# Projection ahead of the transposes of P in the attention turns

### What does this kernel compute?

```python
q = jnp.einsum('bse,hed->bhsd', x, Wq) + bq[None, :, None, :]
k = jnp.einsum('bse,hed->bhsd', x, Wk) + bk[None, :, None, :]
v = jnp.einsum('bse,hed->bhsd', x, Wv) + bv[None, :, None, :]
scores = jnp.einsum('bhsd,bhtd->bhst', q, k) / jnp.sqrt(jnp.float32(DH))
scores = jnp.where(causal[None, None, :, :], scores, -jnp.inf)
attn = jax.nn.softmax(scores, axis=-1)
out = jnp.einsum('bhst,bhtd->bhsd', attn, v)
out = out.transpose(0, 2, 1, 3).reshape(x.shape[0], seq_len, NUM_HEADS * DH)
return out @ Wo + bo
```

### What was edited?

In a step with a slot TensorE issues the projection (or the turning of V) between the P times V unit and the transposes of P; before, it came behind the transposes and, in step 2, behind the transpose of the inverse sums. The instruction lists of the other engines are as they were.

```diff
--- before.py
+++ after.py
@@ -1544,6 +1544,10 @@
                         if not behind and UNIT_OF[s] == 0:
                             pe.wait_ge(xT_ready, NT)
                         weigh_values(it, b, UNIT_OF[s])
+                    if next_turn and s in SLOT_OF:
+                        if SLOT_OF[s] == 0:
+                            pe.wait_ge(w_lo_ready, p + b + 1)
+                        project(it + 1, 1 - b, (SLOTS if behind else FIRST_SLOTS)[SLOT_OF[s]])
                     for k, t0, m in chunks[s]:
 
                         pe.wait_ge(turned_taken[k], it * FILLS + fills[s][k] - 1 + FREE)
@@ -1553,10 +1557,6 @@
                         tr.then_inc(turned[k], 1)
                     if behind and s == INVERT_AT:
                         turn_inverses(it - 1, 1 - b)
-                    if next_turn and s in SLOT_OF:
-                        if SLOT_OF[s] == 0:
-                            pe.wait_ge(w_lo_ready, p + b + 1)
-                        project(it + 1, 1 - b, (SLOTS if behind else FIRST_SLOTS)[SLOT_OF[s]])
                     if not behind and s in TILE_OF:
                         stage1_tile(TILE_OF[s])
                     if not next_turn and s in PREP_AT:
```

### Where does the old version spend its time?

How to read it: one execution, slowest core, us unless ns; L and a number is a source line. 1 busy time by engine, 2 the same in 40 slices (tenths; PEclk the granted TensorE clock), 3 DMA queues, 4 the chain that set the end, 5 groups by cost and what they waited for, 6 DMA issues and landing times.

```text
span 1359.6 us, 28612 instructions
## 1 busy us (share of the span) xinstructions
PE 1269.5 (93%) x9118; PEld 1143.2 (84%) x9118; DVE 1035.6 (76%) x2124; ACT 852.3 (63%) x1950; POOL 501.3 (37%) x537
## 2 busy tenths in 40 slices
PE   5899999999999999999889999999698999999997
PEld 3688888888888888888768888888697999999997
DVE  7677787777778777777767777777666888888878
ACT  4577777777777777777744454444334666666651
POOL 4546677656667765665011000001270000000035
PEclk9899999999999999999999999999698999999999
DMA  6301010011101001100431111101426667666745
GB/s 184 112 16 44 17 43 24 23 43 31 43 15 43 27 20 43 32 30 19 129 114 44 44 44 47 44 25 43 143 101 209 223 224 218 213 218 217 229 133 148
DMA packets 120267, 122.99 MB, mean 90 GB/s; under 512 B 20482, under 2 KB 109078, under 8 KB 120086
## 3 DMA queue, kind: packets, MB, share of 16 engines
q1 hardware_dynamic: 116374, 111.81, 26.6%
q0 software_dynamic: 3840, 10.49, 2.4%
HBM read 93.31 MB, written 28.97 MB: 90 GB/s over the span
## 4 chain that ended last, share of the span: by engine, by line
PE 76%; DVE 8%; ACT 7%; issue 3%; POOL 3%; DMA 2%; DVEq 0%; ACTq 0%; SPq 0%; POOLq 0%
PE sc L1619 11%; PE acc L1726 11%; PE acc L1522 11%; PE acc L1450 9%; PE sc L1503 8%; PE tp L1551 8%; PE acc L1575 4%; PE acc L1699 3%; POOL x_sorted L747 2%; PE sc L1604 2%; ACT arena L1221 2%; PE tp L1679 2%; ACT arena_r L1229 2%; DVE arena_r L852 1%; PE sc L1607 1%
## 5 line engine op out<-in xcount | busy, mean ns | idle before, releaser
L843 DVE TENSOR_REDUCE arena<-sc 128x1 f32<-128x128 f32 (+7 forms) x256 | 191.8, 749 | 73.7 <-PE sc L1506 73.6
L852 DVE TENSOR_TENSOR arena_r<-tp,arena_r 128x512 fp32r<-128x512 f32 (+3 forms) x384 | 201.1, 551 | 42.0 <-ACT arena_r L1229 36.6
L1221 ACT ACTIVATE arena<-sc,arena 128x128 f32<-128x128 f32 (+7 forms) x256 | 190.3, 743 | 29.7 <-DVE arena L843 29.7
L1229 ACT ACTIVATE arena_r<-tp 128x512 fp32r<-128x512 f32 (+3 forms) x384 | 176.5, 492 | 38.3 <-PE tp L1551 32.2
L1503 PE MATMUL sc<-arena_r 128*128 128x512 f32 (+3 forms) x768 | 195.3, 363 | 3.7 <-ACT arena L1221 3.7
L1366 ACT ACTIVATE arena<-sc,b1T 128x256 f32<-128x256 f32 x248 | 104.0, 471 | 148.1 <-PE sc L1619 137.7
L1726 PE MATMUL acc<-arena_r 128*128 128x256 f32 x1488 | 188.5, 287 | 8.7 <-DVE arena_r L1048 8.7
L1726 PEld LDWEIGHTS acc<-arena_r 128*128 128x128 f32 x1488 | 183.4, 195 | 8.8 <-issue 8.8
L1522 PE MATMUL acc<-arena_r 128*128 128x256 f32 (+1 forms) x1280 | 177.5, 286 | 14.0 <-DVE arena_r L852 7.9
L1551 PE MATMUL tp<-ident,arena 128*128 128x128 f32 x1152 | 177.7, 280 | 11.4 <-DVE arena_r L852 11.4
L1522 PEld LDWEIGHTS acc<-arena_r 128*128 128x128 f32 x1280 | 162.4, 192 | 18.1 <-DVE arena_r L852 9.2
(11 more groups left out here) (200 smaller groups left out, 2334.4 us busy)
## 6 DMA issues: line engine op xcount, KB each, us to landing
arena<-in_L_ffn_exp_w_dram SPq DMA_DIRECT2D x23, 1024.0 KB, 5.6
arena<-in_L_ffn_exp_w_dram SPq DMA_DIRECT2D x46, 512.0 KB, 3.8
x_sb<-row_inverses SPq DMA_DIRECT2D x32, 256.0 KB, 3.8
attention_out<-x_sb SPq DMA_DIRECT2D x16, 512.0 KB, 2.7
arena<-attention_out SPq DMA_DIRECT2D x16, 512.0 KB, 4.0
x_sorted<-zero_rows SPq DMA_DIRECT2D x46, 128.0 KB, 1.9
arena<-x_sorted SPq DMA_DIRECT2D x23, 256.0 KB, 3.6
y_sorted<-arena SPq DMA_DIRECT2D x23, 256.0 KB, 5.5
```

The costliest lines, as they stand in the source:

```text
L843: v.tensor_reduce(neg_max[:, s % 2:s % 2 + 1], sc[:, (s % 2) * 1024:(s % 2) * 1024 + n], AX.X, ALU.max, negate=True).then_inc(max_done, 1)
L852: v.tensor_tensor(probT_lo[h][:, t0:t0 + m, at], tp[k][:, 0:m * P].rearrange("p (a b) -> p a b", b=P), probT_hi[h][:, t0:t0 + m, at].bitca ...
L1221: act.activation(prob[s % 2][:, 0:n], sc[:, (s % 2) * 1024:(s % 2) * 1024 + n], ACT.Exp, bias=neg_max[:, s % 2:s % 2 + 1], accum_out=row_s ...
L1229: act.activation(probT_hi[h][:, t0:t0 + m, i % 2 * P:(i % 2 + 1) * P], tp[k][:, 0:m * P].rearrange("p (a b) -> p a b", b=P), ACT.Copy).the ...
```

### How long did it take before?

| | before |
|---|---|
| median of 3 runs | 1357.69 us (1356.84 to 1359.8) |
| the profiled execution's own time | 1361.29 us |
| its span in the trace | 1359.6 us |
| TensorE matmul busy | 1269.5 us (93%) |
| VectorE busy | 1035.6 us (76%) |
| ScalarE busy | 852.3 us (63%) |
| GpSimd busy | 501.3 us (37%) |
| one exponential (L1221), mean | 743 ns |
| one copy of transposes (L1229), mean | 492 ns |
| one matmul of the scores (L1503), mean | 363 ns |

### Did it help?

The edit cost 9.2% of the run time.

The changed kernel takes 1483.67 us (median of 4 runs, 1481.12 to 1486.12), the kernel before 1358.74 us on the same occasions: ratio 1.0918, 95% interval 1.0891 to 1.0946. It is 125 us slower.

The account below looks back on a forecast made before the run. TensorE was taken to set the pace in the attention stage, busy 72.14 of 75 us. New waits, late exponentials and swallowed idle time netted 5.8 x 15 = 87 us, giving 1445 us, 8 times in 10 within 1405 to 1475.

Parts of the forecast that it names:

- What could be gained: Transposes waiting for VectorE's low parts: at most 8.4 us in 500, and not even that, at a step without projection slot.
- The waits for the take: At second slots, TensorE waits for ScalarE's copies, exponential and take: 2.3 us at step 14, 1.5, 1.1 and 0.9 elsewhere.
- The delays behind the second slots: Later transposes delay the exponential of two steps on, about 0.3 us behind most second slots; set against idle time swallowed.
- The sum: Whole loop: net nearly 6 us in each of 15 turns with slots, 5.8 x 15 = 87 us.
- The strongest rival: Each step's transposes come later, delaying low parts, banks and exponentials, and this is the cost; posed with the experiments, no chance given.

### Why the prediction had the right cause and too small a loss

The change made the kernel 125 us slower (1358.74 to 1483.67 us); 87 us were predicted (1445 us, 1405 to 1475), so the time lies above the range.

**The main cause** is that the projection no longer hides ScalarE's work. Behind the transposes, its 1.45 us or so on TensorE ran while ScalarE copied them out, took the exponential and then took the projection. Ahead of the transposes it runs before that chain begins, and TensorE reaches the second slot of the pair with only one set of scores in between. It then waits for the take: 0.98 us at step 2, 1.12 at step 6, 1.32 at step 10, 2.17 at step 14, 5.6 us of the 8.3 us by which a turn grew. At steps 10 and 14 TensorE turns the very piece of V that is taken; at steps 2 and 6 it makes another piece and waits because there is one bank for both. A second bank there was not tried. With ScalarE's take moved ahead of copies and exponential and nothing else altered in the changed kernel, the waits for the take went or shrank to 0.3 us and the time fell from 1483.67 to 1419.05 us. The same move made to the kernel before cost 82 us (1361.03 to 1443.42), so it is no gain in itself. The Trainium skill, "PSUM — Partial Sum Buffer", section "Engine vs sequencer instructions", says that the queues of ScalarE, VectorE and GpSimd are strictly first in, first out. The trace agrees: in one turn the take starts only at 469.01 us, behind an exponential that runs from 467.92, though its projection had ended at 466.59.

Point by point:

- *What could be gained.* The forecast said that next to nothing was to be won from transposes that wait for VectorE's low parts, since that wait stood at a step without a slot. Right: those waits did not shrink; they were 8.4 us in 500 before and 10.7 us in 550 after.
- *The waits for the take.* They were sized at 0.9, 1.1, 1.5 and 2.3 us (steps 2, 6, 10 and 14), together 5.8, from the lengths of copies, exponential and take less the scores. Measured 0.98, 1.12, 1.32 and 2.17, together 5.6. This term was right.
- *The delays behind the second slots.* This is the step that failed. Transposes that end later were said to delay the exponential of two steps on by "about 0.3 us behind most second slots", and this was then cancelled against idle time that the new waits would swallow, so the sum held nothing for it. Measured: steps 3, 4, 7 and 11 grew by 0.55, 0.14, 0.59 and 0.43 us, 1.7 us a turn or 26 us in all. Of this 0.9 us are waits (0.28 and 0.31 for exponentials, 0.31 for a bank of the transposes at step 11), and 0.8 us is lost around them. The projection ahead of the transposes in the second slots alone (steps 2, 6, 10 and 14) gives those same lengths, which shows that late second transposes make them. And there was next to nothing to swallow: the 0.31 us at step 2 are idle time of the weight loads, while between the matmuls themselves 0.02 us were idle, as the timeline of the kernel before shows:

```profile
445.65 0.27 PE L1530 MATMUL acc<-ident,arena 128*16 128x128 f32 x1
445.94 1.19 PE L1450 MATMUL acc<-xT_hi,arena_r 128*128 128x512 f32 x4
```

- *What a wait costs beside its length.* It was left out. The second slots grew by 6.5 us a turn, while TensorE's idle time in them grew by 5.6. Of the 0.9 us between, 0.35 is the clock (step 14 takes 4.29 us on average and 3.94 at full clock). The rest, 0.6 us, and the 0.8 us lost in the steps behind fit with starting again, 1.4 us a turn for seven new waits: when TensorE is busy, six projection matmuls start 0.17 us before the work ahead of them ends, and behind a wait they have nothing to overlap with. The ends of matmuls are modelled in a trace, but the steps' lengths show the excess as well.
- *The sum.* A turn grew by 5.6 (waits for the take) + 0.9 (clock and starting again in the second slots) + 1.7 (steps behind them) + 0.1 (other steps) = 8.3 us, where 5.8 were predicted. In 15 turns this is the gap of 38 us between 87 and 125, of which the steps behind the second slots are 26.

The strongest rival, that late transposes rather than the take are the cost, holds for the smaller part. With only the first slots of the pairs changed the kernel took 1415.82 us, with only the second 1412.31, against 1359.74; in the first case the waits are for the take and for the banks of the transposes. In the second a turn grew by 3.5 us, half of it in the second slots, with waits for the take of 0.36 us at step 2 and 0.77 at step 14, and half behind them. With only steps 13 and 14 changed it took 1398.67 us against 1361.03: that pair pays for itself, without delays of the earlier ones. Why 0.5 us at step 10 comes only with both halves was not taken apart.

### What carries over to other kernels?

Ahead of moving an instruction in an in-order list, ask which other engine's chain runs beside it: here work that depends on nobody was worth most right behind the transposes, which start the longest chain elsewhere, and moving it ahead of them cost 125 us. Follow the chain through the other engine's own order up to the next thing that TensorE needs, for the direct handover and once more for the results two steps on; the second, smaller set of waits was a fifth of this loss. Add something for each new wait, since here seven of them came with 1.4 us a turn beside their length. And read idle time before a change on the matmuls, not on their weight loads: here 0.31 us of idle weight loads stood beside 0.02 us between matmuls.

### What did the hardware show that was not expected?

A wait of 2.17 us was enough for the granted clock to fall, in some turns. The windows view of the kernel after, around step 14 of one turn (stretch, its length, busy time of matmuls, weight loads, VectorE, ScalarE and GpSimd; the clock is the third number from the end):

```profile
463.00:466.00 3.00, 3.00 (x21) 2.55 (x20) 2.97 (x6) 2.08 (x5) 0.30 (x1) 1.00 0.43 175
466.00:469.00 3.00, 1.59 (x13) 1.31 (x11) 1.41 (x4) 1.94 (x4) 0.00 (x0) 1.00 0.00 0
469.00:469.60 0.60, 0.00 (x0) 0.00 (x0) 0.04 (x1) 0.60 (x4) 0.00 (x0) 1.00 0.00 0
469.60:470.60 1.00, 0.84 (x4) 0.84 (x5) 0.00 (x0) 0.84 (x2) 0.08 (x1) 0.50 0.00 0
470.60:472.70 2.10, 2.10 (x12) 2.10 (x10) 0.30 (x1) 0.67 (x2) 1.74 (x1) 0.50 0.00 0
```

TensorE was busy throughout 463 to 466 us and stood idle for 2.17 us before 469.76. The clock is at 0.50 of full speed, the 1.2 GHz level, from 469.60, just before the wait ends, and stays there while TensorE is fully busy again. Step 14 takes 5.35 us in that turn and 3.94 in a turn at full clock. It was longer than 4.1 us in 5 of the 15 turns. With only steps 13 and 14 changed the same wait brought longer dips; this is the windows view of that kernel around its wait:

```profile
168.40:169.90 1.50, 1.35 (x13) 1.35 (x13) 0.00 (x0) 1.05 (x3) 0.59 (x1) 1.00 0.01 0
169.90:173.00 3.10, 2.57 (x14) 2.39 (x13) 2.65 (x5) 1.82 (x5) 1.23 (x1) 0.51 0.01 3
173.00:176.00 3.00, 3.00 (x16) 2.91 (x15) 1.93 (x6) 0.94 (x3) 0.00 (x0) 0.50 0.00 0
```

Here the clock is still full for 1.4 us behind the wait that ended at 168.55 and halved from 170 to 176 us, through 3.00 us of unbroken work. So this run, of a kernel that waits less in all, had the lower mean clock (0.968 against 0.976). Two other runs of that kernel, with clocks of 0.972 and 0.977, took 1398.67 and 1396.2 us against its 1405.91. In the kernel before with ScalarE's take moved, where the wait at step 14 is 1.75 us, the clock fell in that step in 2 of the 15 turns. The Trainium skill, "TensorE: Matmul & The Clock Gate", section "What's actually happening", says that the clock is gated by how busy TensorE has been recently, and knows a half and a full level. The traces agree with the two levels (0.50 and 1.00) and show the fall once within the idle stretch and once 1.4 us behind it. Why the same wait brings it in some turns and not in others was not tried.
